# A fused RWKV block and expert-choice MoE layer: the slot stage rebuilt, and an own order of stages for each of three engines

## The edit

The second ranking falls away: chosen tokens above the threshold and those equal to it are ranked apart, with the slot offset put into the scans' start, and TensorE adds the two results while it transposes them. The slot's parts are computed in floating point, and the one-hot tables are written by compares with tables that GpSimd fills. The low one-hot is made in quarters, and a half's index matmuls wait for one quarter at a time. TensorE, ScalarE and VectorE each get a list of stages of their own, with x1tok and xn2T by single batches; VectorE's exp_sum stages move in its list. The second buffer of the squares lies in another tile (kd in place of the second half of vb). A transposition's bank now waits for the copy that last read that bank, and a batch's second matmul waits for the first of the two operations that follow the one before it.

```diff
-        rel = vb[:, :, :].rearrange("p (s j) t -> p s j t", s=2)
+        rel = [vb[:, 0:4, :], kd[:, 0:4, :]]
...
+        PE_ORDER = [("fold_picked", 1), ("fetch", 0), ("widen", 0), ("fetch", 1), ("narrow", 0), ("widen", 1), ("x1tok", 0), ("x1tok", 1),
+                    ("fetch", 2), ("narrow", 1), ("widen", 2), ("xn2T", 0), ("narrow", 2), ("fetch", 3), ("xn2T", 1), ("up", 0), ("x1tok", 2),
...
+                    ("narrow", 6), ("down", 4), ("widen", 7), ("x1tok", 6), ("x1tok", 7), ("narrow", 7), ("down", 5), ("xn2T", 6), ("x2tok", 0),
+                    ("xn2T", 7), ("up", 6), ("x2tok", 1), ("x2tok", 2), ("up", 7), ("x2tok", 3), ("down", 6), ("x2tok", 4), ("x2tok", 5),
+                    ("down", 7), ("x2tok", 6), ("x2tok", 7)]
...
+        DVE_ORDER = [("exp_sum", 1), ("exp_sum", 2), ("own_expert", 1), ("exp_sum", 3), ("above_state", 0), ("above_state", 1), ("recurrence", 0),
+                     ("indices", 1), ("attended", 0), ("recurrence", 1), ("normalise_x1", 0), ("attended", 1), ("hidden", 0), ("receptance", 0),
...
+            g.iota(hi_table, pattern=[[1, HI], [0, P]], base=SLOT_0 // LO, channel_multiplier=0,
+                   allow_small_or_imprecise_dtypes=True)
+            g.iota(lo_table, pattern=[[1, LO], [0, EH]], base=0, channel_multiplier=0,
+                   allow_small_or_imprecise_dtypes=True).then_inc(tables_ready, 1)
...
-            link(v.tensor_tensor_scan(rank[:, :], onesw[:, :], eq[:, :], 0.0, ALU.mult, ALU.add))
+            v.tensor_tensor_scan(rank[:, :], onesw[:, :], gt[:, :], SLOT_0 - 1.0, ALU.mult, ALU.add)
+            link(v.tensor_tensor_scan(rank_eq, onesw[:, :], eq[:, :], SLOT_0 - 1.0, ALU.mult, ALU.add))
             dve.wait_ge(ties_psum, 1)
 
-            link(v.tensor_scalar(need[:, :], sel_ps[:, 0:1], -1.0, float(KTOP), ALU.mult, ALU.add))
-            link(v.tensor_tensor(need[:, :], need[:, :], sel_ps[:, 1:2], ALU.subtract))
-            link(v.scalar_tensor_tensor(eq[:, :], rank[:, :], need[:, 0:1], eq[:, :], ALU.is_le, ALU.mult))
-            link(v.tensor_tensor(gt[:, :], gt[:, :], eq[:, :], ALU.add))
-            link(v.tensor_tensor_scan(rank[:, :], onesw[:, :], gt[:, :], 0.0, ALU.mult, ALU.add))
-            v.tensor_copy(selc[:, :], rank[:, W - 1:W]).then_inc(selc_ready, 1)
+            v.scalar_tensor_tensor(gt[:, :], rank[:, :], sel_ps[:, 0:1], gt[:, :], ALU.add, ALU.mult)
+            v.scalar_tensor_tensor(eq[:, :], rank_eq, sel_ps[:, 1:2], eq[:, :], ALU.add, ALU.mult).then_inc(slot_ready, 1)
             exp_sum(0)
-            dve.wait_ge(selc_psum, 1)
-            link(v.tensor_copy(need[:, :], sel_ps[:, 2:3]))
-
-            v.scalar_tensor_tensor(eq[:, :], rank[:, :], need[:, 0:1], gt[:, :], ALU.add, ALU.mult).then_inc(slot_ready, 1)
-            exp_sum(1)
             dve.wait_ge(slot_psum, 1)
...
-            def one_hot_lo(g):
-                of_half = lo16[:, P * g:P * g + P].rearrange("p (f e) -> p f e", e=EH)
-                for l in range(LO):
-                    last = v.tensor_scalar(oh_lo[:, g, :, l, :], of_half, float(l), None, ALU.is_equal)
-                last.then_inc(onehot_ready, 1)
+            def one_hot_lo(g, part):
+                fs = slice(NF // 2 * part, NF // 2 * (part + 1))
+                of_part = lo16[:, P * g:P * g + P].rearrange("p (f e) -> p f e", e=EH)[:, fs, :]
+                v.tensor_tensor(oh_lo[:, g, fs, :, :], of_part.unsqueeze(2).broadcast_to([P, NF // 2, LO, EH]),
+                                lo_table.unsqueeze(1).broadcast_to([P, NF // 2, LO, EH]), ALU.is_equal).then_inc(onehot_ready, 1)
...
+            dve.wait_ge(tables_ready, 1)
             one_hot_hi(0)
-            one_hot_lo(0)
+            one_hot_lo(0, 0)
+            one_hot_lo(0, 1)
             one_hot_hi(1)
             own_expert(0)
-            exp_sum(2)
+            one_hot_lo(1, 0)
             indices(0)
-            one_hot_lo(1)
+            one_hot_lo(1, 1)
...
             for g in range(2):
-                pe.wait_ge(onehot_ready, g + 1)
                 for f in range(NF):
+                    if f % (NF // 2) == 0:
+                        pe.wait_ge(onehot_ready, 2 * g + f // (NF // 2) + 1)
...
-                wait(tp_copied, n - 1)
+                bank_free(n)
...
-                wait(x2_ready, b)
+                wait(vv_used, b)
```

More of the change, by code:

```diff
@@ L138, in rwkv_plus_expert_choice @@
         onesw = sb("onesw", [P, W])
-        slot = sb("slot", [P, 2 * P], I32)
-        slot_hi = sb("slot_hi", [P, 2 * P], I32)
-        slot_lo = sb("slot_lo", [P, 2 * P], I32)
+        rank_eq = expo[:, :].bitcast(F32)
         hi16 = sb("hi16", [P, 2 * P], F16)
@@ L151, in rwkv_plus_expert_choice @@
             .rearrange("p (h n) -> p h n", h=HI)
-        fold = sb("fold", [P, P])
+        fold = sb("fold", [P, P], F16)
         own_i = sb("own_i", [P, EH * HI], I32)
         own = sb("own", [P, EH * HI])
-        picked = sb("picked", [P, 2, EH * HI])
+        picked = sb("picked", [P, 2, EH * HI], F16)
         idx = sb("idx", [P, E * NG], U32)
@@ L161, in rwkv_plus_expert_choice @@
         gath_flat = gath[:, :, :, :].rearrange("p e k c -> p (e k c)")
+        tables = gath_flat[:, EH * NG * ROW:].bitcast(F16)
+        hi_table = tables[:, 0:HI * P].rearrange("p (h n) -> p h n", h=HI)
+        lo_table = tables[:, HI * P:HI * P + P].rearrange("p (l e) -> p l e", e=EH)
         WPAD = CH * (P + E)
@@ L187, in rwkv_plus_expert_choice @@
         sl_ps = tp[1]
+        SLOT_0 = (HI * 2 * LO + 1) * LO
         idx_ps = mv_ps[:, 0:E * HI].rearrange("m (g n) -> m g n", g=2)
@@ L254, in rwkv_plus_expert_choice @@
         ties_psum = sem("ties_psum")
-        selc_ready = sem("selc_ready")
-        selc_psum = sem("selc_psum")
+        tables_ready = sem("tables_ready")
         slot_ready = sem("slot_ready")
@@ L272, in rwkv_plus_expert_choice @@
         tp_filled = sem("tp_filled")
-        tp_copied = sem("tp_copied")
+        fetch_copied = sem("fetch_copied")
+        x1tok_copied = sem("x1tok_copied")
+        xn2T_copied = sem("xn2T_copied")
+        vv_used = sem("vv_used")
         terms_ready = sem("terms_ready")
@@ new lines, in rwkv_plus_expert_choice @@
+        ACT_ORDER = [("ln", 0), ("ln", 1), ("eexp", 0), ("fetch", 0), ("gates", 0), ("widen", 0), ("eexp", 1), ("narrow", 0), ("fetch", 1),
+                     ("widen", 1), ("x1tok", 0), ("x1tok", 1), ("mix_terms", 0), ("gates", 1), ("fetch", 2), ("narrow", 1), ("widen", 2),
+                     ("xn2T", 0), ("fetch", 3), ("xn2T", 1), ("narrow", 2), ("squares", 0), ("x1tok", 2), ("x1tok", 3), ("rr", 0), ("widen", 3),
+                     ("ln", 2), ("squares", 1), ("fetch", 4), ("xn2T", 2), ("narrow", 3), ("eexp", 2), ("widen", 4), ("gates", 2), ("mix_terms", 1),
+                     ("xn2T", 3), ("squares", 2), ("narrow", 4), ("mix_terms", 2), ("fetch", 5), ("x1tok", 4), ("x1tok", 5), ("widen", 5),
+                     ("squares", 3), ("fetch", 6), ("rr", 1), ("xn2T", 4), ("ln", 3), ("xn2T", 5), ("eexp", 3), ("gates", 3), ("fetch", 7),
+                     ("narrow", 5), ("widen", 6), ("squares", 4), ("narrow", 6), ("rr", 2), ("widen", 7), ("x1tok", 6), ("x1tok", 7), ("squares", 5),
+                     ("narrow", 7), ("xn2T", 6), ("x2tok", 0), ("mix_terms", 3), ("xn2T", 7), ("squares", 6), ("x2tok", 1), ("rr", 3), ("x2tok", 2),
+                     ("x2tok", 3), ("squares", 7), ("x2tok", 4), ("x2tok", 5), ("x2tok", 6), ("x2tok", 7)]
@@ new lines, in rwkv_plus_expert_choice @@
+        DVE_ORDER = [("exp_sum", 1), ("exp_sum", 2), ("own_expert", 1), ("exp_sum", 3), ("above_state", 0), ("above_state", 1), ("recurrence", 0),
+                     ("indices", 1), ("attended", 0), ("recurrence", 1), ("normalise_x1", 0), ("attended", 1), ("hidden", 0), ("receptance", 0),
+                     ("hidden", 1), ("exp_sum", 4), ("exp_sum", 5), ("normalise_x1", 1), ("above_state", 2), ("x2", 0), ("hidden", 2),
+                     ("recurrence", 2), ("attended", 2), ("hidden", 3), ("receptance", 1), ("x2", 1), ("normalise_x1", 2), ("exp_sum", 6),
+                     ("exp_sum", 7), ("x2", 2), ("above_state", 3), ("x2", 3), ("hidden", 4), ("hidden", 5), ("receptance", 2), ("recurrence", 3),
+                     ("attended", 3), ("x2", 4), ("normalise_x1", 3), ("x2", 5), ("hidden", 6), ("receptance", 3), ("hidden", 7), ("x2", 6),
+                     ("x2", 7)]
@@ L325, in rwkv_plus_expert_choice @@
         SPLIT_FROM = 7
[L327 to L330, removed]
+        fills = [(kind, n) for kind, n in PE_ORDER if kind in ("fetch", "x1tok", "xn2T")]
+        tp_turn = {fill: n for n, fill in enumerate(fills)}
         act_squares = [(b, j) for b in range(B) for j in range(NJ) if b < SPLIT_FROM or j % 2 == 0]
@@ L589, in fetch @@
                     act.wait_ge(idx_psum, 2)
-                a.copy(xg[:, e % 2, :], tp[n % 2][:, :]).then_inc(tp_copied, 1)
+                a.copy(xg[:, e % 2, :], tp[n % 2][:, :]).then_inc(fetch_copied, 1)
             def widen(e):
```

(120 more changed lines are left out.)

21 lines of the change are left out of this document (5 added, 16 removed).

## The computation

```python
def attention(x):                      # x is xn, (B=8, T=512, C=128)
    x_prev = shift(x)
    k, v, r = split(layernorm(x, g1, b1) @ W_tm)
    k, v, r = mix with x_prev by tmk, tmv, tmr; r = sigmoid(r)
    y = wkv(time_decay, time_first, k, v)   # log-sum-exp recurrence over T
    x = x + r * y
    xn = layernorm(x, g2, b2)
    kk = mix(xn @ W_cm, xp, cmk)            # C -> 4C
    rr = sigmoid(mix(xn, xp, cmr))
    return x + rr * (square(relu(kk)) @ W_cp)

def experts(xn):                       # 4096 tokens, E=8, each expert takes its 512 best
    S = softmax(xf @ Wr + br)
    G, idx = top_k(S.T, 512)
    mid = silu(xf[idx] @ W_up[group] + b_up)
    out = mid @ W_down + b_down
    return zeros.at[idx].add(G * out)
```

## The kernel as it stood

| what | value |
|---|---|
| time, median of 3 runs (lowest to highest) | 254.21 us (251.96 to 254.62) |
| the profiled execution's own time | 253.41 us |
| its span | 251.7 us |
| busy TensorE matmul / VectorE | 187.0 us (74%) / 205.2 us (82%) |
| busy ScalarE / GpSimd | 148.1 us (59%) / 148.2 us (59%) |
| GpSimd's 24 scatter-adds from one buffer, L472 | 42.3 us busy, 15.9 us idle ahead of them, released by earlier adds (10.1 us) |
| chain that ended last, by engine | VectorE 44%, TensorE 36%, issue 12% |

### Profiler output for the unedited kernel

One profiled execution on the slowest core, in us unless ns is written; L12 is line 12 of the kernel. 1 busy time (PEld: TensorE's weight loads), 2 busy tenths in 40 slices (PEclk: granted clock), 3 DMA queues, 4 the chain that ended last, 5 costly groups with the idle time before them and its releaser, 6 DMA issues.

```text
span 251.7 us, 2956 instructions
## 1 busy us (share of the span) xinstructions
PE 187.0 (74%) x797; PEld 109.2 (43%) x797; DVE 205.2 (82%) x626; ACT 148.1 (59%) x242; POOL 148.2 (59%) x156
## 2 busy tenths in 40 slices
PE   1994999897810052732998888999799999999910
PEld 1882554434200052510764662755374745444500
DVE  3856699999999989599999999999998996758210
ACT  2255248584727100159486889987765998994210
POOL 8233999990000005878877785968667657763640
PEclk9999799999975555555699999999999999999985
DMA  6900321139690000211222232322233324238892
GB/s 170 278 3 1 87 83 38 46 92 214 147 365 0 0 1 9 46 33 33 47 55 55 55 47 21 31 21 21 26 30 31 32 21 37 21 28 83 82 141 27
DMA packets 28532, 16.12 MB, mean 64 GB/s; under 512 B 7446, under 2 KB 27718, under 8 KB 28486
## 3 DMA queue, kind: packets, MB, share of 16 engines
q0 software_dynamic: 9856, 6.43, 21.6%
q1 hardware_dynamic: 18230, 9.51, 13.5%
q10 hardware_dynamic: 432, 0.01, 0.1%
HBM read 9.52 MB, written 8.52 MB: 72 GB/s over the span
## 4 chain that ended last, share of the span: by engine, by line
DVE 44%; PE 36%; issue 12%; DMA 2%; DVEq 1%; ACT 1%; POOL 1%; ACTq 0%
PE mv_ps L1241 10%; PE mm L1231 6%; DVE st L961 4%; PE mm L1061 3%; DVE st L870 3%; PE mv_ps L1165 3%; PE small L1231 3%; DVE xtok L920 3%; PE moe L1209 2%; DVE xT L975 2%; DVE ca L972 2%; DVE ca L971 2%; DVE ca L974 2%; DVE ca L973 2%; DVE hit L769 2%
## 5 line engine op out<-in xcount | busy, mean ns | idle before, releaser
L464 POOL DMA_INDIRECT gath<-xn_rows,idx x32 | 37.5, 1173 | 49.9 <-DVE idx L934 40.0
L472 POOL DMA_INDIRECT out<-xtok,idx x24 | 42.3, 1761 | 15.9 <-DMA out<-xtok,idx 10.1
L1200 PE MATMUL moe<-xtok,wup 128*128 128x512 f32 (+1 forms) x48 | 26.6, 669 | 9.8 <-ACT htok L598 4.8
L1241 PE MATMUL mv_ps<-vb,wcp 128*128 128x512 f32 x64 | 28.8, 592 | 0.0
L433 POOL TENSOR_SCALAR htok<-xtok,negm,rs 128x128 f32<-128x128 f32 x32 | 17.3, 552 | 12.5 <-issue 8.4
L1209 PE MATMUL moe<-wdn,htok 128*128 128x128 f32 (+1 forms) x192 | 23.8, 281 | 0.0
L1209 PEld LDWEIGHTS moe<-wdn,htok 128*128 128x128 f32 (+1 forms) x192 | 22.8, 195 | 1.7 <-issue 1.0
L1231 PE MATMUL mm<-rb,wcm 128*128 128x512 f32 x44 | 21.5, 597 | 2.3 <-DVE vb L1014 2.3
L598 ACT ACTIVATE htok<-moe,bup 128x512 f32<-128x512 f32 (+1 forms) x24 | 16.4, 689 | 7.9 <-PE moe L1200 7.8
L569 ACT ACTIVATE st<-st,weps 128x1024 f32<-128x1024 f32 x4 | 4.6, 1147 | 26.8 <-DVE st L870 26.8
L640 ACT ACTIVATE vb<-vb 128x512 f32<-128x512 f32 x30 | 18.5, 617 | 3.2 <-DVE vb L1014 3.1
(11 more groups left out here) (202 smaller groups left out, 460.0 us busy)
## 6 DMA issues: line engine op xcount, KB each, us to landing
xtok<-in_x SPq DMA_DIRECT2D x8, 256.0 KB, 5.5
xn_rows<-htok SPq DMA_DIRECT2D x4, 512.0 KB, 3.4
out<-ca POOLq DMA_DIRECT2D x8, 256.0 KB, 5.3
wdn<-in_W_down SPq DMA_DIRECT2D x2, 512.0 KB
wup<-in_W_up SPq DMA_DIRECT2D x1, 682.0 KB
gath<-xn_rows,idx POOLq DMA_INDIRECT x32, 2.7
out<-xtok,idx POOLq DMA_INDIRECT x24, 3.3
wdn<-in_W_down SPq DMA_DIRECT2D x1, 340.0 KB
```

What stands on the lines that cost most here:

```text
L464: g.indirect_dma_start(out=gath[:, e, k, :], out_offset=None, in_=xn_rows[:, :], in_offset=bass.IndirectOffsetOnAxis(ap=idx[:, e * NG + k: ...
L472: g.indirect_dma_start(out=out_rows, out_offset=bass.IndirectOffsetOnAxis(ap=idx[:, e * NG + k:e * NG + k + 1], axis=0), in_=weighted(e)[: ...
L1200: t.matmul(moe[j % 2][0:fj, :], wup[:, e // EG, P * j:P * j + fj], xg[:, e % 2, :], start=True, stop=True).then_inc(up_psum, 1)
L1241: last = t.matmul(mv_ps[:, :], wcp[:, j, :], rel[:, b % 2, j, :], start=(j == 0), stop=(j == NJ - 1))
```

## Expected

The prediction took GpSimd's chain as the bound: first output add at 220 us, plus 13 us of adds and 8 us behind them, a 241 us span; plus 2.5 us to the median and 0.5 us for waits, 244 us, range 239 to 250.

## Measured

The kernel now needs 4.0% less time.

The kernel after took 243.07 us (median of 4 runs, 242.2 to 244.32), the kernel before beside it 253.41 us. The ratio is 0.9598, with a 95% interval from 0.9521 to 0.9676: the change makes the kernel about 4% faster. The span of the profiled execution is 242.0 us, against 251.7 us before. Medians here are over all runs, ratios over those that did not fall into a slower state of the chip.

What follows compares the result with a forecast made beforehand.

Steps and rivals of the forecast that it cites:

- from the span to the median: Timed median against profiled span: 2.5 us more, plus 0.5 us for output adds that still wait for TensorE.
- GpSimd's chain sets the end.: GpSimd's gathers, scatter-adds and output adds were taken to end last; their chain moves 5 us sooner, to 220 us.
- the eight adds: GpSimd's output adds at the end: about 1.35 us each with small gaps, 13 us, if TensorE is ahead by then.
- 8 us behind them: From the end of GpSimd's last output add to the end of the span: 8.1 us before, taken as 8.
- The first gather comes about 6 us sooner.: Start of GpSimd's chain behind the slot stage: first gather, at 97.19 us before, about 6 us sooner.
- The ranking and one scan: Slot stage: dropping the second ranking and its round trip saves 2 to 3 us; one scan leaving the path, 1.2 us.
- the compares of the low one-hot: Slot stage on VectorE: 64 compares of 6.8 us become four of 4.9 us, half the gain before the first gather.
- the overlap: Slot stage: splitting the one-hot lets about half of 3.7 us of TensorE's index matmuls overlap.
- 1 us for the second half of the indices.: Slot stage: the second half of the indices stands behind a recurrence, costing 1 us of the first gather's gain.
- The new order has perhaps 10 to 20 us to win.: Last 62 us: bringing later batches' matmuls forward on TensorE, with VectorE less full, could win perhaps 10 to 20 us.
- the strongest way to a slower kernel: In-order queues block each other, TensorE's tail ends 6 us later: 257 us; slower by over 1% had chance 0.07.
- The estimate that a compare with a table costs as much as a multiply of the same size: Low one-hot on VectorE: each of four table compares was priced like the multiply, 1224 ns.

## Afterwards

### Why the prediction was right, and where it was not

The time was forecast at 244 us, and it was 243.07 us. The span was forecast at 241 us, and it was 242.0 us; from the span to the median 3.0 us were added, and it was 1.07 us. The direction and the size were right. The chain that was to set the end was the wrong one, and that the size came out so near is in good part luck.

**The main cause.** The one-hot part of the slot stage sets when VectorE, and behind it TensorE, can start on the rest, and the change makes that part shorter and lets the index matmuls run under it. With single compares (one instruction for each value) and TensorE's waits for whole halves put back alone the kernel took 249.4 us, and the last output add, counted from the compare that ends the selection, started 6.65 us later than in the kernel after (163.30 against 156.65 us); the whole change brings 9.70 us by that count (166.35 us before). With the new slot stage and the old lists of stages the kernel took 245.99 us, and 6.33 us of the 9.70 us were there. Step by step, with the new lists throughout, the 9.70 us split into 3.51 us for waiting by quarters, 3.14 us for compares with a table, 2.43 us for the rest of the slot stage (the second ranking dropped, the slot's parts in floating point, two scans moved into a wait) and 0.62 us for the new lists on the old slot stage. Put on last, on the new slot stage, the lists bring 3.37 us. TensorE's granted clock is not the main cause: 6.93 us of the 9.70 us are gained by the time VectorE starts its first stage behind the slot stage (27.67 us from that compare before, 20.74 us after), and from 76 us up to there the clock is granted at 0.50 in both kernels.

**"GpSimd's chain sets the end."** This step failed. The prediction moved that chain by 5 us, to a first output add at 220 us, let the eight adds take 13 us where they had taken 18.4 us, "if TensorE is ahead by then", and added 8 us behind them. TensorE's queue had no term of its own in the sum. The first output add moved by 2.89 us only, and TensorE's last transposes by 9.33 us, from 240.35 to 231.02 us. With three quarters of the scatter-adds left out the kernel still took 243.75 us, and its last add, counted from the compare, started only 0.62 us sooner, so GpSimd's chain had room. In the kernel before, the adds had already waited 8.0 us for ScalarE's copies of TensorE's transposes, which is the sign that TensorE's queue was the one that ended last. It was luck that TensorE's chain moved just far enough for both chains to end together: the last two adds still waited 0.80 and 0.68 us.

**"The first gather comes about 6 us sooner."** It came 4.36 us sooner, counted from the compare. The ranking and one scan were priced at 2 to 3 us plus 1.2 us and brought 2.43 us together; the compares of the low one-hot were priced at about 0.95 us, and the compares brought 0.78 us; the overlap was priced at about 1.85 us and brought 1.13 us. Two things were not priced: the high one-hot's compares fell as well, from 1.72 to 1.22 us for each half, and a quarter's compare of 1.22 us now stands ahead of the first indices.

**"1 us for the second half of the indices."** From the first gather to the first output add GpSimd's chain took 128.0 us, and it takes 129.1 us after the change, 1.1 us longer, but only as larger terms cancelled. The wait for the second indices behind the recurrence was 2.12 us, and the new lists make two experts' results late: GpSimd waited 4.83 and 3.18 us for ScalarE where it had waited about 2 us for its own transfers. Against that its 32 gathers took 33.5 us instead of 37.5 us; why was not tried. So the first output add came at 222.29 us and not at 220 us mainly because the first gather was late. The eight adds then took 12.0 us (222.29 to 234.24 us) instead of 13 us, and 7.8 us instead of 8.1 us came behind the last one. These errors cancelled to 1 us of span.

**"The new order has perhaps 10 to 20 us to win."** It had far less. With the new slot stage and the old lists the kernel took 245.99 us, a ratio of 0.9799, and the last add came 3.37 us later than with the new lists. On the old slot stage the lists gave 0.62 us, and the time did not move beyond its interval (ratio 0.9958, 0.9912 to 1.0004). In the last 62 us TensorE was already busy for 59.73 us, so that an order could hardly fill it more; idle time of VectorE beside a full TensorE was not time to be won. That the blocking of in-order queues would take the gain back, the strongest way to a slower kernel, was not seen.

**Compares.** The estimate that a compare with a table costs as much as a multiply of the same size held: 1219 ns against 1224 ns. The old form ran 32 compares of 128 elements in 3.36 us (87.11 to 90.47 us), about 105 ns each. The Trainium skill, "Vector Engine (DVE) Microarchitecture Reference", section 5.2, gives about 75 ns as the fixed cost of each instruction behind others and 1.0417 ns per element at one element a cycle. The Trainium skill, "VectorE: DVE Perf Modes", section "The perf-mode tier table", has four elements a cycle for such a 16-bit compare with a constant; an estimate from the two is 75 + 33 = 108 ns, and the trace agrees.

### What to carry to other kernels

Where one engine writes a table and another consumes it, hand it over in parts: waiting by quarters instead of halves gave 3.5 us here, as much as the rewritten compares (3.1 us). Before pricing a chain, look at what its last instructions wait for: adds that wait 8.0 us for another engine's product are not the chain that sets the end. Time saved in a stage ahead of a full engine came through nearly whole here (6.95 us by the stage's end gave 6.33 us at the last add, with the lists unchanged), while a new order of the stages behind it gave 0.62 us on the old slot stage and 3.37 us on the new one.

### What the runs showed of the hardware that was not expected

The start of the slot stage, at the compare that ends the selection, scatters by almost 4 us between profiles of kernels whose code up to there is practically the same (73.58 to 77.46 us), while the stretch behind it repeats to 0.01 us (156.65 us twice, from that compare to the last output add). A difference of 3 us between two spans says little until both are counted from the same event.

A stage that starts sooner also met TensorE's clock differently. The windows of TensorE's start on the experts (from:to us, length, then busy us and count of PE, PEld, DVE, ACT, POOL, then granted clock, DMA share, GB/s), after the change, then with TensorE waiting for both quarters of a half, then before the change:

```profile
102.00:106.00 4.00, 3.31 (x4) 1.17 (x4) 3.95 (x7) 2.98 (x3) 1.97 (x2) 0.50 0.23 52
106.00:110.00 4.00, 1.97 (x7) 0.73 (x6) 3.87 (x6) 1.87 (x3) 2.49 (x2) 0.95 0.02 4
```

```profile
106.00:110.00 4.00, 3.75 (x4) 1.17 (x4) 3.94 (x8) 2.44 (x3) 0.89 (x1) 0.50 0.16 35
110.00:114.00 4.00, 1.95 (x3) 0.74 (x4) 3.87 (x5) 1.26 (x2) 2.63 (x3) 0.50 0.01 4
114.00:118.00 4.00, 3.78 (x29) 3.27 (x27) 2.62 (x4) 3.88 (x5) 3.08 (x4) 0.89 0.22 52
```

```profile
118.00:122.00 4.00, 2.51 (x6) 1.25 (x6) 3.80 (x5) 2.48 (x4) 3.25 (x3) 0.50 0.18 39
```

After the change the granted clock reaches 0.95 right behind the first widening matmuls; with waits for whole halves it stays at 0.50, the 1.2 GHz level, for another 8 us, and before the change it is still there from 118 to 122 us. From VectorE's first stage behind the slot stage to the last output add the kernel with whole halves needs 136.77 us, the kernel after 135.91 us and the kernel before 138.68 us. How much of these differences, 0.86 us and 2.77 us, the clock makes was not tried.
